# Reordering one tile step of a linear-attention pass on four engines

### What is the reference?

```python
# L0_attn_x: (2, 1024, 512); 16 heads of 32, chunks of 64 rows
h = layernorm(x) * (1 + ca) + sa
q, k, v = (heads(h @ W.T + b) for W, b in ...)
g = sigmoid(heads(h @ Wg.T + bg))
q = elu(rope(q)) + 1.0
k = elu(rope(k)) + 1.0
def step(S, Z, qi, ki, vi, gi):            # one chunk
    S = S + einsum('bhtd,bhte->bhde', ki, vi)
    Z = Z + ki.sum(axis=2)
    num = einsum('bhtd,bhde->bhte', qi, S)
    den = einsum('bhtd,bhd->bht', qi, Z)[..., None] + 1e-06
    return S, Z, gi * num / den
x = x + ga * (out @ Wo.T + bo)
h = layernorm(x) * (1 + cb) + sb
x = x + gb * ffn(h)                        # router, top 4 of 32 experts, shared expert
```

### What was edited?

Nothing is computed differently; the functions of a step are called in another order on each of the four engines. TensorE now does k, v, the first half of the chunk states, the transpose of the output tile, the transpose for the router, q, the second half of the states, the router, and the rest as before. VectorE evicts q ahead of the second state update, takes the low half of the next hT before q's rotation, and evicts g and writes the attention output ahead of the second norm; `residual` is cut in two (`residual`, `mean2`). ScalarE converts the output tile ahead of k's exponentials and the next hT ahead of q's. GpSimd does q's sine product ahead of the second mask product.

```diff
--- before.py
+++ after.py
@@ -489,12 +489,12 @@
                         block_diagonal(j, b, 0)
                     if real(j, b, 2):
                         scaled_bias(j, b)
+                    if real(j, b, 0):
+                        sine(j, b, "q")
                     if real(j, b, 1):
                         block_diagonal(j, b, 1)
                     if real(j, b, -2):
                         root1(j, b)
-                    if real(j, b, 0):
-                        sine(j, b, "q")
                     if real(j, b, 2):
                         root2(j, b)
 
@@ -564,17 +564,16 @@
                     if last_step(j, b):
                         act.wait_ge(k_mm, NT)
                         shared.gu_high(act, 0, 0)
+                    if real(j, b, 2):
+                        oT_high(j, b)
                     if real(j, b, 0):
                         exponential(j, b, "k")
-                    if real(j, b, 2):
-                        oT_high(j, b)
                     if real(j, b, 1):
                         qT_copy(j, b)
-                    if real(j, b, 0):
-                        exponential(j, b, "q")
                     if real(j, b, -1):
                         hT_high(j, b)
                     if real(j, b, 0):
+                        exponential(j, b, "q")
                         tanh(j, b)
 
                 def tail():
@@ -761,6 +760,9 @@
                     else:
                         dve.wait_ge(gb_out, 32)
                     nc.vector.tensor_tensor(x2[bl][:], proj[:], xres[bl][:], ALU.add).then_inc(x2_done, 1)
+
+                def mean2(j, b):
+                    jl, bl = lag(j, b, 2)
                     wait_tile(dve, x2_done, j, b, 2)
                     nc.vector.bn_stats(st2[:], x2[bl][:]).then_inc(st2_done, 1)
                     wait_tile(dve, st2_done, j, b, 2)
@@ -820,47 +822,48 @@
                         cosine(j, b, "k")
                     if real(j, b, 1):
                         running_state(j, b, 0)
-                    if real(j, b, 3):
-                        h2T_low(j, b)
                     if real(j, b, 0):
                         rotated(j, b, "k")
                     if last_step(j, b):
                         shared.gu_low(dve, 0, 0)
+                    if real(j, b, 3):
+                        h2T_low(j, b)
+                    if real(j, b, 2):
+                        oT_low(j, b)
                     if real(j, b, 0):
                         v_evict(j, b)
+                        q_evict(j, b)
+                    if real(j, b, -2):
+                        mean1(j, b)
                     if real(j, b, 1):
                         running_state(j, b, 1)
+                    if real(j, b, 3):
+                        logits_copy(j, b)
                     if real(j, b, 0):
                         features(j, b, "k")
-                    if real(j, b, 2):
-                        oT_low(j, b)
-                    if real(j, b, 3):
-                        logits_copy(j, b)
-                    if real(j, b, -2):
-                        mean1(j, b)
-                    if real(j, b, 0):
-                        q_evict(j, b)
                         cosine(j, b, "q")
                     if real(j, b, -2):
                         norm1(j, b)
+                    if real(j, b, 2):
+                        residual(j, b)
+                    if real(j, b, -1):
+                        hT_low(j, b)
                     if real(j, b, 0):
                         rotated(j, b, "q")
                     if real(j, b, 2):
-                        residual(j, b)
+                        mean2(j, b)
+                    if real(j, b, 0):
+                        g_evict(j, b)
                     if last_step(j, b):
                         running_state(8, 0, 0)
                     if real(j, b, 0):
                         features(j, b, "q")
                     if last_step(j, b):
                         running_state(8, 0, 1)
-                    if real(j, b, -1):
-                        hT_low(j, b)
+                    if real(j, b, 1):
+                        output(j, b)
                     if real(j, b, 2) and not last_step(j, b):
                         norm2(j, b)
-                    if real(j, b, 0):
-                        g_evict(j, b)
-                    if real(j, b, 1):
-                        output(j, b)
 
                 def tail():
                     norm2(7, 1)
@@ -870,6 +873,7 @@
                     output(8, 0)
                     h2T_low(8, 0, psS[:, 1])
                     residual(8, 0)
+                    mean2(8, 0)
                     oT_low(8, 1)
                     norm2(8, 0)
                     shared.mid_mult(dve, 0, 0)
@@ -877,6 +881,7 @@
                     shared.mid_low(dve, 0, 0)
                     h2T_low(8, 1, bank[3])
                     residual(8, 1)
+                    mean2(8, 1)
                     shared.gu_low(dve, 2, 2)
                     norm2(8, 1)
                     logits_copy(8, 1)
@@ -1008,20 +1013,19 @@
                 def step(j, b):
                     if real(j, b, 0):
                         k_project(j, b)
+                        v_project(j, b)
                     if real(j, b, 1):
                         chunk_states(j, b, 0)
+                    if real(j, b, 2):
+                        oT_turn(j, b)
                     if real(j, b, 3):
                         h2T_turn(j, b)
                     if real(j, b, 0):
-                        v_project(j, b)
+                        q_project(j, b)
                     if real(j, b, 1):
                         chunk_states(j, b, 1)
-                    if real(j, b, 2):
-                        oT_turn(j, b)
                     if real(j, b, 3):
                         router(j, b)
-                    if real(j, b, 0):
-                        q_project(j, b)
                     if real(j, b, 1):
                         wait_tile(pe, oT_lo, j, b, 2)
                         qT_turn(j, b)
```

### Where does the old version spend its time?

The page is one execution under the profiler, slowest core; times in us unless marked ns, Lnnn a source line. Parts: engine busy times, 40 slices in busy tenths (PEclk is TensorE's granted clock), DMA queues, the critical chain, the costliest instruction groups (busy, mean ns, idle before and its releaser), DMA issues.

```text
span 927.6 us, 12127 instructions
## 1 busy us (share of the span) xinstructions
PE 864.3 (93%) x4415; PEld 630.7 (68%) x4416; DVE 533.7 (58%) x893; ACT 202.0 (22%) x349; POOL 239.0 (26%) x221
## 2 busy tenths in 40 slices
PE   3579899999999999998999999999999999999995
PEld 1256677777777777786786766676677576666674
DVE  3777999989999998866832332222233122133357
ACT  1321222222222223233112131111222111122111
POOL 0112455544444445410001211212221120221100
PEclk9789999999999999998999999999999999999998
DMA  8710212222221213439359868875878695892564
GB/s 303 258 68 1 90 69 93 79 68 68 68 79 68 83 64 106 164 118 365 115 155 373 278 205 312 270 275 191 288 244 289 230 338 182 283 282 74 184 232 182
DMA packets 65132, 166.83 MB, mean 180 GB/s; under 512 B 12352, under 2 KB 12992, under 8 KB 64448
## 3 DMA queue, kind: packets, MB, share of 16 engines
q1 hardware_dynamic: 51328, 121.94, 37.8%
q10 hardware_dynamic: 8640, 31.46, 9.0%
q0 software_dynamic: 5120, 12.85, 5.7%
HBM read 140.25 MB, written 25.97 MB: 179 GB/s over the span
## 4 chain that ended last, share of the span: by engine, by line
PE 50%; DVE 3%; issue 1%; ACT 0%; DMA 0%; DVEq 0%; ACTq 0%
PE psum L100 35%; PE psum L1734 8%; PE psum L1754 5%; PE psum L1720 1%; DVE acc L1496 1%; PE psum L1742 1%; DVE rows L185 0%; ACT area L177 0%; DVE area L189 0%; DVE acc L1490 0%; DVE acc L1482 0%; DMA tables<-in_tables 0%; PE psum L1709 0%; PE psum L1699 0%; DVE acc L1564 0%
## 5 line engine op out<-in xcount | busy, mean ns | idle before, releaser
L100 PE MATMUL psum<-area 128*128 128x512 f32 x1056 | 256.9, 398 | 7.4 <-DVE area L166 3.8
L100 PEld LDWEIGHTS psum<-area 128*128 128x128 f32 x1056 | 196.7, 190 | 62.3 <-issue 18.1
L100 PE MATMUL psum<-area,hT 128*128 128x512 f32 x768 | 196.9, 405 | 12.4 <-DVE hT L774 11.2
L100 PEld LDWEIGHTS psum<-area,hT 128*128 128x128 f32 x768 | 141.0, 190 | 47.8 <-DVE hT L774 14.4
L100 PE MATMUL psum<-tokens,area 128*128 128x512 f32 x528 | 127.5, 394 | 0.0
L1356 POOL DMA_INDIRECT x_scratch<-ye,row_of_slot x32 | 45.8, 1430 | 313.0 <-DVE ye L1512 217.7
L100 PEld LDWEIGHTS psum<-tokens,area 128*128 128x128 f32 x528 | 97.4, 188 | 24.4 <-issue 4.9
L185 DVE TENSOR_TENSOR rows<-sil,psum 128x512 f32<-128x512 f32 x44 | 30.2, 687 | 120.3 <-PE psum L100 119.7
L456 POOL TENSOR_TENSOR scratch<-scratch,sin_t 128x512 f32<-128x512 f32 x32 | 52.9, 1655 | 108.3 <-DVE scratch L702 96.5
L1734 PE MATMUL psum<-wx_gu,xs 128*64 128x352 f32 x512 | 79.3, 462 | 0.0
L1734 PEld LDWEIGHTS psum<-wx_gu,xs 128*64 128x64 f32 x512 | 35.3, 137 | 39.7 <-issue 39.7
(11 more groups left out here) (146 smaller groups left out, 1002.3 us busy)
## 6 DMA issues: line engine op xcount, KB each, us to landing
wx_gu<-in_wg_x SPq DMA_DIRECT2D x32, 704.0 KB, 6.8
wx_gu<-in_wu_x SPq DMA_DIRECT2D x32, 704.0 KB, 9.3
wx_dn<-in_wd_x SPq DMA_DIRECT2D x32, 512.0 KB, 5.7
tokens<-h2T_scratch ACTq DMA_DIRECT2D x6, 2048.0 KB, 9.2
area<-h2T_scratch ACTq DMA_DIRECT2D x6, 2048.0 KB, 9.3
h2T_scratch<-h2T SPq DMA_DIRECT2D x16, 512.0 KB, 2.9
scratch<-in_wmod SPq DMA_DIRECT2D x6, 1024.0 KB, 5.6
wx_dn<-in_wd_x SPq DMA_DIRECT2D x32, 192.0 KB, 6.2
```

The costliest lines, as they stand in the source:

```text
L100: last = nc.tensor.matmul(out, l, r, start=start and n == 0, stop=stop and n == len(passes) - 1)
```

### How fast was the old version?

| | before |
|---|---|
| median of 3 runs | 929.76 us |
| the profiled execution, its own time | 929.39 us |
| its span in the profile | 927.6 us |
| PE (TensorE matmul) busy | 864.3 us, 93% |
| DVE (VectorE) busy | 533.7 us, 58% |
| POOL (GpSimd) busy | 239.0 us, 26% |
| ACT (ScalarE) busy | 202.0 us, 22% |
| mean granted TensorE clock | 0.981 of full speed |

### What did the forecast say?

The prediction took TensorE as the limit, busy 48.49 us of a 50 us stretch. Losing about 0.7 us in each of 13 to 14 steady steps sums to 9 us: 929.76 - 9 = 921 us, range 917 to 927 us.

### What happened to the run time?

The kernel now needs 0.68% less time.

| | before | after |
|---|---|---|
| median | 929.57 us (5 runs, 929.34 to 930.72) | 923.37 us (5 runs, 921.80 to 924.83) |
| ratio, with its 95% interval | | 0.9932 (0.9917 to 0.9947) |
| profiled execution, time and span | 929.39 us, 927.6 us | 923.37 us, 921.6 us |
| mean granted TensorE clock | 0.981 | 0.984 |

The kernel is 6.2 us faster.

What follows compares the result with a forecast made beforehand.

Steps and rivals of the forecast that it cites:

- The wait goes: Steady steps, before the k projection: TensorE's repeated wait for the next hT's low half, 0.78 us each, vanishes.
- the subtraction for hT end 1.7 us ahead of the next k projection: VectorE in steady steps: with copy and subtraction ahead of q's work, the subtraction ends about 1.7 us before that projection.
- VectorE has room: VectorE in steady steps: 10% of a step is idle, enough for idling about 1 us and k's later rotation.
- The prediction's way to a slower time: VectorE, held at the first state update and stalled beside GpSimd, adds about 0.3 us a step: 934 us; slower, chance 0.09.
- The idle time of about 1 us that VectorE was to have for the first state product: After k's cosine VectorE must sit idle about 1 us in a step for the first state product, now behind v.
- GpSimd's second mask: In steady steps, the mask behind q's sine still ends some 4 us before the numerators.
- The rotation starts together with or ahead of the mask: K's rotation on VectorE, 1.65 us beside GpSimd's 1.31 us mask, now starts together with or ahead of that mask.
- Nothing behind the attention should give it back: After the attention: the gain is kept, since the expert layer is also bound by TensorE.
- The count of TensorE's own work: Steady steps: no TensorE work is added, so each step loses about 0.7 us of some 20.9.
- The first state product behind v: TensorE in steady steps: new waits could come from this product, but VectorE has room for its part.

### Why the time was forecast well and the reason was wrong

**The measured outcome.** 923.37 us against 929.57 us before, 6.2 us less; the forecast was 921 us, range 917 to 927 us. The main cause is the first full step of the pipeline, (0, 0). There VectorE evicted q behind k's features, which waited 2.04 us for ScalarE's exponentials (1.28 us of it a table load), and TensorE stood still 4.96 us for it, then ran its next twelve matmuls in 4.46 us instead of 3.04 us. By the end of the second full step the changed kernel led by 6.15 us. With that eviction put back in this one step, and all else changed, the kernel took 930.15 us: nothing was won. With the first full step alone changed, in the places of q's eviction, the mean and hT on VectorE and ScalarE, and all else as before, it took 923.94 us. Moving q's eviction alone in that step gave 925.53 us; the other part was the next hT, on which TensorE then waited 2.71 us.

**"The wait goes": the step that failed.** The prediction said that the repeated wait of 0.78 us for the low half of the next hT would vanish and shorten each steady step by 0.7 us, 9 us in sum. The wait stayed at 9.4 us over 12 steps. Ten steady steps took 21.00 us each before (150.94 to 360.94) and 20.94 us after (145.12 to 354.47), so all of them together gave about 1 us at most. The prediction had the subtraction for hT end 1.7 us ahead of the next k projection, as if VectorE were free for the residual and it once ScalarE had copied hT. In the step shown VectorE came to it 3.1 us after the copy had ended, and TensorE waited 0.61 us.

**"VectorE has room": why it failed.** The 10% idle time (8% over 250 us, 20 us) was taken as free. But 10.7 us of it was VectorE's own wait for q's matmuls, in a circle with TensorE's wait for hT. In the new order VectorE waits for TensorE nowhere in the steady steps, so its own pass through a step, with what GpSimd does to it, is the period. Per step the change took off the q wait (0.97 us) and 1.04 us of the first operation of the norm (1.78 us to 0.74 us), and put on 1.12 us at q's cosine (0.69 us to 1.81 us), 0.53 us of waiting for the root, which GpSimd now computes behind the second mask, and 0.44 us of waiting for k's sine. That is 2.01 us off and 2.09 us on, for a step that changed by 0.06 us. With the two masks cut to 8 of 132 columns the step fell to 20.14 us and the kernel to 911.2 us, so the stretched operations and the wait for k's sine, which both went, were the limit; the wait for the root stayed. With the subtraction moved ahead of the residual TensorE's waits for hT went, but the step stayed at 20.85 us and the kernel at 922.16 us. The prediction's way to a slower time, VectorE stalled beside GpSimd as the limit, is thus what the steady steps showed; only the 0.3 us that it was to add to each did not come. The idle time of about 1 us that VectorE was to have for the first state product did not come at all; GpSimd's second mask ended 2.8 us ahead of the numerators, not 4 us, and TensorE did not wait for it.

**"The rotation starts together with or ahead of the mask": wrong by 0.15 us, and that was enough.** The wait for k's sine, not seen in advance, put the rotation at 239.22, just behind the mask's start at 239.07, and it took 1.73 us, against 1.65 us before. In these traces a VectorE operation that reads two SBUF operands and starts behind a GpSimd product takes about its own length from the time at which that product is nearly over: the mask ended at 240.39 and the rotation at 240.95. The same operations took 0.68 to 0.74 us when none was under way. The Trainium skill, page "SBUF — State Buffer", section "Who interferes with whom", says that a VectorE instruction with two SBUF inputs contends with a GpSimd instruction that reads SBUF, and that issue order decides who blocks. The trace agrees both ways: GpSimd's sine for q took 1.67 us when it started behind q's cosine and 1.29 us when it did not, and VectorE's stretched operations are those that started second.

**"Nothing behind the attention should give it back": it held, but the attention's own last step did.** From the 48 matmuls of the shared expert to the end the lead stayed at 6.0 us. The last step had lost 4.4 us of it. There VectorE's subtraction for the shared expert's weights stands ahead of the router's low half and waited 1.37 us for ScalarE. TensorE waited 1.11 us at the router and 1.68 us for a state, and the output projection between them ran slow, 1.05 us for pairs of matmuls that take 0.63 us elsewhere. The tail regained 2.7 us: its wait for oT was 0.9 us instead of 2.1 us, and the projection behind it took 2.90 us instead of 4.31 us. The last 1.3 us came behind a wait of nearly equal length in both kernels (3.76 and 3.64 us): 24 matmuls took 8.50 us before and 7.36 us after.

These two gains of the clock, about 2.5 us together, are not shown to be the work of the order. With the old order in the tail and the last step, and only the first full step changed, the same wait of 2.10 us came, but the projection took 2.9 us and the 24 matmuls 7.33 us. In every other trace the 24 took between 7.07 and 7.36 us. How often each kernel meets the slow clock there one trace of each can't show. With the last step in the old order the median was 921.80 us, but its interval overlaps that of the change, so the price of the last step stays open.

**What was right.** The count of TensorE's own work: 20.9 us less the wait of 0.7 us is 20.2 us, and without waits a step took 20.14 us. The first state product behind v did no harm; no wait of TensorE for it shows in the steady steps. The first full steps were not looked at: the prediction took the steady steps for the whole, and a gain of about the expected size from another place fell into the range. That was luck.

### What carries over to other kernels?

A software pipeline's first steps have other waits than its steady ones, because the work that fills them later is missing; read the longest single wait in the fill (here 4.96 us, once) beside the repeated one (0.78 us, 12 times). When two engines wait for each other in a circle, the idle time of neither is room: add up what each would do alone, with operations stretched by a neighbour counted at the length they will have in the new order. A right total is no proof of the reason: look whether the wait that was meant to go has gone. And when the starts of the same work are compared between two traces, look behind each wait whether the clock was the same.

### What did the runs show of the hardware?

- A short wait of TensorE was sometimes followed by a slow clock, and cost more than itself. With the subtraction ahead of the residual, the router waited 0.62 us in three steps. Two of them took 22.84 and 22.63 us, with the output projection slow; the third took 21.10 us at full clock. In the last step a wait of 1.11 us at the router was followed by a slow projection in the changed kernel, and one of 1.10 us was not in this one. So the length of the wait alone does not tell. The stretch of the step of 22.63 us shows the granted clock at 0.92, between its two levels of 1.2 and 2.4 GHz in the mean:

```profile
249.20:271.90 22.70, 22.05 (x123) 17.27 (x122) 20.79 (x37) 5.40 (x9) 10.62 (x9) 0.92 0.21 69
```

- Behind the wait of 4.96 us in the first full step twelve matmuls took 4.46 us, against 3.04 us where the wait was 1.32 us; the granted clock from 55 to 75 us was 0.83 and 1.00. The Trainium skill, page "TensorE: Matmul & The Clock Gate", section "What's actually happening", has the two levels, and calls the slow one the default that activity releases; these matmuls agree.
- Stretched VectorE operations count as busy, not as waiting. VectorE was busy 229 us of the 250 after the change and 214 us with GpSimd's masks cut to 8 of 132 columns, at the same work per step.
